# Attention contexts turned through DRAM instead of by TensorE, in a 16-sequence transformer step

## What was changed

A context round is no longer turned by TensorE. SyncE stores U to DRAM ("keep"), loads the rows of sums as 128x64 and the rows of contexts by feature ("sums"); VectorE inverts the sums in one pass ("inverses", after a beat); SyncE stores the inverses and loads each row back eight times over, so that they stand beside the contexts ("turn"); GpSimd multiplies ("norm own", "norm past") and adds the two past halves. Only the past rounds of the last sequence keep the old way. GpSimd also adds x to the output, which leaves by feature, x being loaded turned; the host turns the array at the end. The small tasks are spread anew over the beats. The sums of ones hold 2 for the past, for the mean, and the scale factors move into other constants.

```diff
 def odd_slot(i):
-    small = {0: ("xnT", i + 1), 1: ("ctx past 3", i - 2), 3: ("q", i + 1), 4: ("k", i + 1),
-             5: ("max own 1", i), 6: ("ffn y", i), 7: ("rctxT", i - 2), 9: ("gate", i - 2), 12: ("fin", i - 2),
-             13: ("max past 0", i - 1), 14: ("v", i + 1), 15: ("ctx own 0", i)}
-    pool = [("rsum", i - 2), ("max own 1", i), ("split q", i + 1), ("split k", i + 1), ("mix", i - 2),
-            ("gated", i - 2), ("max past 0", i - 1)]
-    sync = [("load x", i + 2), ("max own 1", i), ("store g", i), ("stack q", i + 1), ("stack k", i + 1),
-            ("store out", i - 2), ("max past 0", i - 1)]
-    return Slot(("own", i), ("past", i - 1), small, pool, sync)
+    small = {0: ("xnT", i + 1), 3: ("q", i + 1), 4: ("k", i + 1), 5: ("max own 1", i), 7: ("ffn gate 0", i + 1),
+             8: ("ffn up 0", i + 1), 10: ("ffn gate 1", i + 1), 11: ("gate", i - 2), 13: ("max past 0", i - 1),
+             14: ("v", i + 1)}
+    pool = [("max own 1", i), ("split q", i + 1), ("norm past", i - 2), ("mix", i - 2), ("split k", i + 1),
+            ("max past 0", i - 1), ("gated", i - 2)]
+    sync = [("keep past 3", i - 2), ("sums past 1", i - 2), ("load x", i + 2), ("turn past 1", i - 2), ("max own 1", i),
+            ("stack q", i + 1), ("stack k", i + 1), ("keep own 0", i), ("max past 0", i - 1)]
+    return Slot(("own", i), ("past", i - 1), small, pool, sync, {3: ("past 1", i - 2)})
 def even_slot(i):
-    small = {1: ("ffn gate 0", i + 1), 2: ("ctx own 1", i), 3: ("ctxT", i), 4: ("o", i),
-             5: ("max past 1", i - 1), 6: ("ctx past 0", i - 1), 7: ("rq", i), 8: ("ffn up 0", i + 1),
-             9: ("ffn gate 1", i + 1), 10: ("ctx past 1", i - 1), 11: ("ffn up 1", i + 1),
-             12: ("max own 0", i + 1), 13: ("ffn gate 2", i + 1), 14: ("ctx past 2", i - 1),
-             15: ("ffn up 2", i + 1)}
-    pool = [("max past 1", i - 1), ("split rq", i), ("max own 0", i + 1), ("xn", i + 2)]
-    sync = [("load late", i - 1), ("max past 1", i - 1), ("stack rq", i), ("max own 0", i + 1)]
-    return Slot(("past", i - 1), ("own", i + 1), small, pool, sync)
+    small = {0: ("ffn up 1", i + 1), 2: ("ffn gate 2", i + 1), 3: ("ffn up 2", i + 1), 5: ("max past 1", i - 1), 7: ("o", i),
+             8: ("ffn y", i + 1), 10: ("rq", i), 12: ("max own 0", i + 1)}
+    pool = [("max past 1", i - 1), ("norm own", i), ("split rq", i), ("max own 0", i + 1), ("xn", i + 2)]
+    sync = [("keep own 1", i), ("sums own", i), ("store out", i - 2), ("load late", i - 1), ("turn own", i), ("keep past 0", i - 1),
+            ("max past 1", i - 1), ("keep past 1", i - 1), ("sums past 0", i - 1), ("store g", i + 1), ("turn past 0", i - 1),
+            ("keep past 2", i - 1), ("max own 0", i + 1), ("stack rq", i)]
+    return Slot(("past", i - 1), ("own", i + 1), small, pool, sync, {3: ("own", i), 11: ("past 0", i - 1)})
 def numbered(*tasks):
...
-            e.wait_ge(emptied["ctx past"], (4 * i + 4))
+            e.wait_ge(emptied["ctx past"], 4)
             halves = ctx_past[:].rearrange("p s g q w d -> p (s g q) w d")
-            ops.tensor_tensor(ctx_sum[:].rearrange("p s (g d) -> p (s g) d", d=D), halves[:, :, 0, :], halves[:, :, 1, :], ALU.add).then_inc(rsum_done, 1)
+            ops.tensor_tensor(ctx_sum.rearrange("p s (g d) -> p (s g) d", d=D), halves[:, :, 0, :], halves[:, :, 1, :], ALU.add).then_inc(rsum_done, 1)
         def mix(e, ops, i):
-            e.wait_ge(emptied["rctxT"], (i + 1))
-            ops.tensor_tensor(diff[:], rT[:], oT[o_buffer(i)][:], ALU.subtract).then_inc(mix_done, 1)
-            ops.tensor_tensor(both[:], rT[:], oT[o_buffer(i)][:], ALU.add).then_inc(mix_done, 1)
+            rT_made(e, i)
+            if i > 0:
+                e.wait_ge(out_made, i)
+            ops.tensor_tensor(diff, rT[:], oT[o_buffer(i)][:], ALU.subtract).then_inc(mix_done, 1)
+            ops.tensor_tensor(both, rT[:], oT[o_buffer(i)][:], ALU.add).then_inc(mix_done, 1)
         def gate_product(e, ops, i):
             e.wait_ge(mix_done, (2 * i + 2))
             e.wait_ge(emptied["gate"], (i + 1))
-            ops.tensor_tensor(diff[:], tanh_g[:], diff[:], ALU.mult).then_inc(gated_steps, 1)
+            ops.tensor_tensor(diff, tanh_g[:], diff, ALU.mult).then_inc(gated_steps, 1)
             e.wait_ge(gated_steps, (3 * i + 1))
-            ops.tensor_tensor(diff[:], diff[:], both[:], ALU.add).then_inc(gated_steps, 1)
+            ops.tensor_tensor(diff, diff, both, ALU.add).then_inc(gated_steps, 1)
             e.wait_ge(late_loaded, (32 * i + 32))
             e.wait_ge(gated_steps, (3 * i + 2))
-            ops.tensor_tensor(diff[:], diff[:], g_late[:], ALU.mult).then_inc(gated_steps, 1)
+            ops.tensor_tensor(diff, diff, g_late[:], ALU.mult).then_inc(gated_steps, 1)
...
-                    src = x[i:i + 1]
-                    sp.dma_start(x_late[:], src.rearrange("o (s p) f -> p (o s) f", p=128)).then_inc(late_loaded, 16)
+                    src = xT[i:i + 1]
+                    sp.dma_start(x_late[:], src.rearrange("o p s -> p (o s)")).then_inc(late_loaded, 16)
                 elif name == "store out":
-                    sp.wait_ge(emptied["fin"], (i + 1))
+                    sp.wait_ge(out_made, (i + 1))
                     dst = out[i:i + 1]
-                    sp.dma_start(dst.rearrange("o (s p) f -> p (o s) f", p=128), x_late[:]).then_inc(out_stored, 16)
+                    sp.dma_start(dst.rearrange("o p s -> p (o s)"), x_late[:]).then_inc(out_stored, 16)
+                elif name.startswith("keep"):
+                    _, kind, n = name.split()
+                    n = int(n)
+                    sp.wait_ge(U_filled[kind], UROUNDS[kind] * i + n + 1)
+                    dst = u_d[i:i + 1, n if kind == "own" else 2 + n]
+                    sp.dma_start(dst.rearrange("o p s -> p (o s)"), U[:, n % 2, :]).then_inc(U_kept[n % 2], 16)
+                elif name.startswith("sums"):
+                    which = name[5:]
+                    first = {"own": 0, "past 0": 2, "past 1": 4}[which]
+                    rows = u_d[i, first:first + 2].rearrange("n (h c) s -> (n h) c s", c=SLOT)
+                    for m in (first, first + 1):
+                        kind, n = ("own", m) if which == "own" else ("past", m - 2)
+                        sp.wait_ge(U_kept[n % 2], 16 * kept(kind, i, n))
+                    sp.dma_start(sums[which][:], rows[:, D, :]).then_inc(sums_fetched[which], 16)
+                    if which == "own":
+                        if i > 0:
+                            sp.wait_ge(ctxT_made, i)
+                        sp.dma_start(ctx_own[:], rows[:, 0:D, :]).then_inc(ctx_fetched["own"], 16)
+                    else:
+                        if i > 0:
+                            sp.wait_ge(rT_steps, 2 * i)
+                        p = int(which[5:])
+                        for w in range(PAST):
+                            sp.dma_start(ctx_two[64 * p:64 * p + 64, w, :], rows[w::PAST, 0:D, :]).then_inc(ctx_fetched["past"], 16)
+                elif name.startswith("turn"):
+                    which = name[5:]
+                    n = list(sums).index(which)
+                    sp.wait_ge(inverted[which], i + 1)
+                    sp.dma_start(inv_d[i, n], sums[which][:]).then_inc(inverses_kept[which], 16)
+                    if i > 0:
+                        sp.wait_ge(ctxT_made if which == "own" else out_made, i)
+                    sp.wait_ge(inverses_kept[which], 16 * i + 16)
+                    rows = inv_d[i, n].rearrange("h (o s) -> h o s", o=1)
+                    if which == "own":
+                        sp.dma_start(inv_own[:], rows.to_broadcast([HEADS, D, S])).then_inc(ctx_fetched["own"], 16)
+                    else:
+                        p = int(which[5:])
+                        for w in range(PAST):
+                            sp.dma_start(inv_past[64 * p:64 * p + 64, w, :], rows[w::PAST].to_broadcast([HEADS // PAST, D, S])
+                                         ).then_inc(ctx_fetched["past"], 16)
...
-                elif kind in ("ctx own", "ctx past"):
-                    pe.wait_ge(U_filled[kind[4:]], nth(name, i))
-                elif kind == "ctxT":
-                    pe.wait_ge(emptied["ctx own"], (2 * i + 2))
+                elif kind == "ctx past":
+                    pe.wait_ge(U_filled["past"], 4 * i + n + 1)
                 elif kind == "o":
-                    pe.wait_ge(emptied["ctxT"], (i + 1))
+                    pe.wait_ge(ctxT_made, (i + 1))
                 elif kind == "rq":
                     pe.wait_ge(emptied["o"], (i + 1))
...
-                elif kind == "fin":
-                    pe.wait_ge(gated_steps, (3 * i + 3))
+                    rT_made(pe, i)
...
                     nc.tensor.matmul(Z[:], Wg_own, oT[o_buffer(i)][:], start=True, stop=False)
                     last = nc.tensor.matmul(Z[:], Wg_past, rT[:], start=False, stop=True)
-                elif kind == "fin":
```

(178 more changed lines are left out.)

56 lines of the change are left out of this document (27 added, 29 removed).

## The program it belongs to

```python
xn = layernorm(x)
q, k, v = heads(xn @ Wq + bq), heads(xn @ Wk + bk), heads(xn @ Wv + bv)
output = merge(softmax(q @ k.T * SCALE) @ v) @ Wo + bo
rq = heads(output @ Wrq + brq)
rk, rv = heads(past @ Wrk + brk), heads(past @ Wrv + brv)
recursive = merge(softmax(rq @ rk.T * SCALE) @ rv).mean(over the 2 past states)
gate = sigmoid(concat(output, recursive) @ Wg + bg)
s = output * (1 - gate) + recursive * gate
h = silu(xn @ w_gate.T) * (xn @ w_up.T)          # weights dequantized from int
out = x + s * silu(h @ w_down.T)
```

## Baseline

| what | before |
|---|---|
| time, median of 3 runs | 1623.51 us (1621.99 to 1624.62) |
| profiled execution, its time and its span | 1622.75 us, 1620.9 us |
| busy: PE, DVE, ACT, POOL | 1503.9 (93%), 1428.3 (88%), 1261.0 (78%), 399.4 us (25%) |
| chain that ended last, by engine | PE 64%, DVE 32%, issue 3%, ACT 1% |
| DMA queue q1 | 77.03 MB, 19.6% of 16 engines' span |
| 256 KB transfers, issue to landing: x_in, g_d, g_late, out | 2.8, 2.0, 2.8, 2.3 us |
| GpSimd product of 128x512 (diff<-tanh_g,diff) | 1279 ns |

### Its profile

The page is one execution under the profiler, slowest core; times in us unless marked ns, Lnnn a source line. Parts: engine busy times, 40 slices in busy tenths (PEclk is TensorE's granted clock), DMA queues, the critical chain, the costliest instruction groups (busy, mean ns, idle before and its releaser), DMA issues.

```text
span 1620.9 us, 26955 instructions
## 1 busy us (share of the span) xinstructions
PE 1503.9 (93%) x9724; PEld 534.1 (33%) x9724; DVE 1428.3 (88%) x2402; ACT 1261.0 (78%) x2440; POOL 399.4 (25%) x628
## 2 busy tenths in 40 slices
PE   8999999999999999999999999999999999999996
PEld 6423323333333333333333333333333333233332
DVE  6888999899898998989999898998989989889982
ACT  3577887788787887878788787887878778778776
POOL 3313104112313142330313213141330341200210
PEclk9999999999999999999999999999999999999998
DMA  5221211031311113121031312113121033110100
GB/s 135 68 60 42 58 39 44 15 80 36 81 29 45 46 35 81 30 66 43 16 80 36 81 29 48 43 34 81 31 65 48 12 79 64 31 48 10 25 22 28
DMA packets 66755, 78.74 MB, mean 49 GB/s; under 512 B 5440, under 2 KB 37312, under 8 KB 66624
## 3 DMA queue, kind: packets, MB, share of 16 engines
q1 hardware_dynamic: 66624, 77.03, 19.6%
HBM read 14.09 MB, written 8.39 MB: 14 GB/s over the span
## 4 chain that ended last, share of the span: by engine, by line
PE 64%; DVE 32%; issue 3%; ACT 1%; POOL 0%; POOLq 0%; DVEq 0%; ACTq 0%
PE MX L662 23%; PE CT L701 21%; DVE top_own L842 13%; DVE top_past L842 12%; PE Z L551 3%; PE Z L642 3%; PE Z L639 2%; PE Z L637 2%; DVE hg L890 2%; DVE hT L894 1%; PE Z L614 1%; PE Z L628 1%; PE Z L632 1%; PE Z L609 1%; PE Z L611 1%
## 5 line engine op out<-in xcount | busy, mean ns | idle before, releaser
L746 ACT ACTIVATE probs<-SC 128x512 f32<-128x512 f32 x2024 | 1091.4, 600 | 251.3 <-PE SC L684 249.9
L842 DVE TENSOR_REDUCE top_past<-MX 128x2 f32<-128x512 f32 x1024 | 646.4, 685 | 88.0 <-PE MX L662 78.7
L842 DVE TENSOR_REDUCE top_own<-MX 128x1 f32<-128x512 f32 x1000 | 631.2, 683 | 56.2 <-PE MX L662 46.4
L662 PE MATMUL MX<-stack_rk,stack_rq 32*128 32x512 f32 x960 | 298.1, 495 | 34.3 <-DVE top_past L842 30.8
L662 PE MATMUL MX<-stack_k,stack_q 32*128 32x512 f32 x1000 | 305.0, 495 | 21.8 <-DVE top_own L842 18.5
L684 PE MATMUL SC<-stack_q,stack_k 32*128 32x512 f32 x1024 | 316.6, 495 | 0.0
L684 PE MATMUL SC<-stack_rq,stack_rk 32*128 32x512 f32 x960 | 300.3, 495 | 0.0
L701 PE MATMUL CT<-probs,past_values 128*32 128x512 f32 x2048 | 274.0, 607 | 5.0 <-ACT probs L746 5.0
L701 PE MATMUL CT<-probs,values 128*32 128x512 f32 x2048 | 272.7, 605 | 0.0
L662 PEld LDWEIGHTS MX<-stack_k,stack_q 32*128 32x128 f32 x1000 | 117.5, 181 | 361.7 <-DVE top_own L842 310.5
L662 PEld LDWEIGHTS MX<-stack_rk,stack_rq 32*128 32x128 f32 x960 | 115.6, 181 | 359.0 <-DVE top_past L842 315.7
(11 more groups left out here) (135 smaller groups left out, 1274.4 us busy)
## 6 DMA issues: line engine op xcount, KB each, us to landing
stack_q<-parts_q SPq DMA_DIRECT2D x64, 256.0 KB, 4.7
stack_k<-parts_k SPq DMA_DIRECT2D x64, 256.0 KB, 4.8
stack_rq<-parts_rq SPq DMA_DIRECT2D x60, 256.0 KB, 4.7
x_in<-x SPq DMA_DIRECT2D x16, 256.0 KB, 2.8
g_d<-g_new SPq DMA_DIRECT2D x16, 256.0 KB, 2.0
g_late<-g_d SPq DMA_DIRECT2D x16, 256.0 KB, 2.8
x_late<-x SPq DMA_DIRECT2D x16, 256.0 KB, 3.2
out<-x_late SPq DMA_DIRECT2D x16, 256.0 KB, 2.3
```

The lines of the kernel that those rows point to most:

```text
L662: nc.tensor.matmul((MX[BANK[n]] if wide is None else (MX + SC)[wide])[:], qs[rows, group, st * 128:(st + 1) * 128], ks[rows, group, :], st ...
L746: nc.scalar.activation(probs[:, beat % PBUF, u, :], (SC[BANK[n]] if wide is None else all_banks[wide])[:], ACT.Exp, scale=SCALE).then_inc( ...
L842: nc.vector.tensor_reduce(top[kind][:, half, u, :, c, st], (MX[BANK[n]] if maxima_bank(s, n) is None else (MX + SC)[maxima_bank(s, n)])[:] ...
```

## On the chip

The kernel now needs 1.2% more time.

The kernel takes 1643.6 us instead of 1623.7, ratio 1.0122 [1.0104, 1.0139]: 1.2% slower. 1565 us was forecast. The profiled execution of after took 1644.39 us, its span is 1641.3 us.

What follows compares the result with a forecast made beforehand. A loop of TensorE, three maxima banks and VectorE was taken as the bound; overlapping savings of 5.7 us (TensorE) and 3.2 us (VectorE) counted 3.9 us a sequence, over about 15 sequences 1623.5 - 58 = 1565 us, 8 in 10 between 1530 and 1605.

Steps and rivals of the forecast that it cites:

- the 58 us of gain: Whole kernel: the saving of 3.9 us a sequence over about 15 sequences, taken from 1623.5 us.
- What bounds the kernel: Steady middle: a loop between TensorE and VectorE through three PSUM banks holds the kernel, 2.71 us a bare beat.
- Nine transposes of 0.63 us taken from TensorE and 3.2 us net from VectorE give 3.9 us a sequence.: Side tasks of each sequence: TensorE loses 5.7 us, VectorE 3.2 us net; the savings overlap, 3.9 us counted.
- the upper bound that was used: VectorE's three new reciprocals of 128x64: at most 1.6 us, at twice the 128x32 row.
- A freed beat falls to 2.71 us: Beats that lose a side task: each falls to the bare loop's 2.71 us, no lower.
- The strongest other side: Late DRAM round trip stalls VectorE and TensorE: some 2 us at three places, 6 a sequence, 1655 us; slower 0.13.

## Looking back

### Why the prediction was wrong

The main cause of the slower time is TensorE's clock. The profiled execution of the changed kernel falls to half of it six times in the steady part, and those sequences take 14.3 us more than their neighbours at full clock; with four idle transposes a sequence at the one place before the falls, and nothing else, the kernel took 1627.9 us instead of 1643.6. That the 58 us of gain did not come has two further causes: most of the removed work had cost no time, and the new order of the tasks lost much of what the rest had won. In numbers: the old kernel with three quarters of the work left out, in the old order, took 1596.2 us, a gain of 26. The changed kernel lost 15.7 us to the clock, 15.5 to the order (1627.9 against 1612.4 us with the feed-forward tasks moved apart as well), and lies another 16 above 1596.2 with both mended.

- *What bounds the kernel* was right: a loop of TensorE, three maxima banks and VectorE, with 2.71 us for a bare beat. It is 2.70 us after the change.
- *Nine transposes of 0.63 us taken from TensorE and 3.2 us net from VectorE give 3.9 us a sequence.* This term was mis-sized first of all. In the loop TensorE waits for VectorE's reductions, and four transposes fit into that wait. The trace of before shows a bare beat and then the beat with the turn of the output, each from one group of CT products to the next (start us, us, line, operation):

```profile
626.66 1.06 PE L701 MATMUL CT<-probs,values 128*32 128x512 f32 x8
...
629.37 1.07 PE L701 MATMUL CT<-probs,values 128*32 128x512 f32 x8
...
630.80 0.66 PE L551 MATMUL Z<-ident,diff 128*128 128x128 f32 x4
...
632.08 1.06 PE L701 MATMUL CT<-probs,values 128*32 128x512 f32 x8
```

  Both take 2.71 us. With three quarters of the transposes left out of the old kernel, about 3.0 us of work, a sequence went from 97.1 to 96.6 us. With three quarters of VectorE's passes left out as well, 2.5 us more, it went to 95.5. The prediction credited both savings, less an overlap; of 5.5 us of work only 1.5 us was time, 26 us over the whole kernel (1596.2), where a quarter of each turn still ran. The three inversions came out at 0.54 us each, 1.6 us together, the upper bound that was used.
- *A freed beat falls to 2.71 us* held for the removed tasks, but the beats between which they had lain were not left as they were. The prediction priced what was deleted and not the new order. That puts a task that needs the one bank Z right behind a feed-forward gate three times a sequence. Z is freed by VectorE only after two reductions and a pass, TensorE waits in program order, and those beats took 3.58, 4.45 and 3.59 us, against 2.92, 3.78 and 3.09 with a beat between. Moving four entries of the table brought a sequence at full clock from 97.7 to 96.3 us, and the kernel to 1623.6 us, still with falls of the clock.
- *The strongest other side*, a round trip through DRAM that comes late to VectorE or TensorE, was the wrong one. The inversions have no idle time before them, and the transfers rose from 19.6% to 28.7% of the 16 engines' span without a wait of TensorE or VectorE for one in the steady part; only GpSimd waited, up to 5.0 us at a time. One late transfer lies outside it, and it is of the feared kind: the maxima of the own attention are ready at 1383.2 us, but SyncE, which first waits 2.7 us until inverses are stored, issues them at 1387.1. TensorE's wait by the trace of after, 1340 to 1400 us (engine, line, what was waited for: us in total, times, longest us):

```profile
PE SC L760 <- DMA stack_q<-topT_own: 2.0, 1, 2.0
```

  A clock fall of 13.7 us follows it. The two slots around it take 106.6 us, 5.7 more than in before (100.9). Most of that is the clock's: with the idle work in place TensorE still waits 1.3 us there, no fall follows, and the two slots take 102.3 us.
- *The clock* was not in the prediction. The old kernel holds 1.00 up to 1597 us, and that was taken as given. The beat before the falls, beat 1 of the even slot, held a feed-forward gate in the old table and nothing in the new one; there TensorE waits twice for a maxima bank. The old kernel with its table kept and 5.5 us less work a sequence has no fall in the steady part, which points to the emptied beat and not to the smaller amount of work. The Trainium skill, TensorE: Matmul & The Clock Gate, section "A second HAM failure mode: psum-queue depth-cycling", says of another kernel, in bf16, that a TensorE that idles briefly between groups of matmuls while it cycles through PSUM banks makes the clock swing between its two levels. The trace of after agrees in part: waits of 0.55 and 0.70 us for a maxima bank, then 0.50 of the clock for 6.8 us; but four of ten sequences have the same waits and no fall.

With the order mended and the idle work in place the kernel takes 1612.4 us, 11 us below the one before. So the change has a gain, about a fifth of the forecast one. Of the 16 us from there to 1596.2 about 8 lie in the steady sequences, 96.3 us against 95.5. The inversions explain little of it: the three beats in which VectorE inverts take 2.92, 3.09 and 2.79 us, and like beats without an inversion 2.92, 2.92 and 2.70, at most 0.3 us a sequence. The rest stays open.

### What to carry to other kernels

Where two engines hand over in a short ring, work of the engine that waits is free, and taking it away wins little; price each removed task by its beat with and without it, not by its duration. When a table of tasks is rewritten, price the new neighbours too: a shared bank wants a free beat between a task whose reader is slow and the next user. And ask what else a task did where it stood: here a feed-forward gate had kept TensorE busy in a beat that, left empty, has two waits and was followed by the falls of the clock.

### What was not expected of the hardware

TensorE at 89% of the span can still lose its clock. The falls came after a stretch with only two gaps, of 0.53 to 0.55 and about 0.70 us, in six of the ten sequences that have it. A fall to half clock for 6.8 us cost 2.4 to 2.7 us, one of 3.4 us cost 1.5. 0.66 us of transposes that nobody reads, in the first gap, kept the clock at 1.00 through the steady part of the profiled execution; as much work three and five beats later did not. In a kernel with less TensorE work than before (1474.5 us busy instead of 1503.9), but the old table, the clock held there too: in these runs it was where the work lies, and not its sum.
